# First weights loaded as rows and transposed by TensorE, x transposes placed among value steps

**Profile.** The page is one execution under the profiler, slowest core; times in us unless marked ns, Lnnn a source line. Parts: engine busy times, 40 slices in busy tenths (PEclk is TensorE's granted clock), DMA queues, the critical chain, the costliest instruction groups (busy, mean ns, idle before and its releaser), DMA issues.

```text
span 910.8 us, 17336 instructions
## 1 busy us (share of the span) xinstructions
PE 883.3 (97%) x5072; PEld 780.7 (86%) x5072; DVE 649.5 (71%) x1259; ACT 441.3 (48%) x1221; POOL 494.3 (54%) x442
## 2 busy tenths in 40 slices
PE   7788999999999999999999999999999999999888
PEld 6677989889898989889898988989898988989766
DVE  5877868677676867767686867767686876768574
ACT  4645625454453535354462545455353545446632
POOL 2237546556564656565564655656464655555940
PEclk9799999999999999999999999999999999999889
DMA  9443655352626344362725435262724435253302
GB/s 253 75 94 76 117 92 95 66 93 66 106 52 122 68 84 91 61 98 69 115 52 104 86 71 97 60 102 52 132 58 90 90 63 92 72 113 93 82 12 82
DMA packets 422786, 79.57 MB, mean 87 GB/s; under 512 B 405616, under 2 KB 409712, under 8 KB 422768
## 3 DMA queue, kind: packets, MB, share of 16 engines
q1 hardware_dynamic: 422768, 79.34, 44.3%
HBM read 60.43 MB, written 18.87 MB: 87 GB/s over the span
## 4 chain that ended last, share of the span: by engine, by line
PE 90%; DVE 4%; ACT 2%; POOL 2%; issue 1%; SPq 1%; DMA 0%; DVEq 0%; ACTq 0%; POOLq 0%
PE bank L796 76%; PE bank L825 6%; PE bank L826 6%; PE bank L787 1%; SPq L325 0%; ACT xT L570 0%; POOL wvT L452 0%; POOL pT L464 0%; DVE acc L1273 0%; DVE stats L1288 0%; POOL acc L538 0%; DMA raw<-in_ctx 0%; DVE neg_max L1021 0%; ACT qkT L570 0%; DVE found_max L1018 0%
## 5 line engine op out<-in xcount | busy, mean ns | idle before, releaser
L796 PE MATMUL bank<-wvT,ctxT 128*128 128x256 f32 x1536 | 187.2, 283 | 0.2 <-DVE attn_sum L1038 0.2
L796 PEld LDWEIGHTS bank<-wvT,ctxT 128*128 128x128 f32 x1536 | 185.6, 192 | 0.5 <-DVE attn_sum L1038 0.4
L796 PE MATMUL bank<-xT,wqT 128*128 128x512 f32 x768 | 180.8, 391 | 1.5 <-POOL wkT L452 1.5
L796 PE MATMUL bank<-ctxT,wkT 128*128 128x512 f32 x768 | 180.2, 390 | 0.0
L796 PEld LDWEIGHTS bank<-ctxT,wkT 128*128 128x128 f32 x768 | 144.7, 189 | 30.1
L796 PEld LDWEIGHTS bank<-xT,wqT 128*128 128x128 f32 x768 | 143.6, 189 | 30.9 <-DVE scores_area L1012 1.7
L796 PE MATMUL bank<-woT,attnT 128*128 128x512 f32 x720 | 166.2, 390 | 0.0
L991 DVE TENSOR_TENSOR qkT<-bank,qkT 128x512 fp32r<-128x512 f32 x128 | 86.2, 683 | 100.6 <-ACT qkT L570 100.6
L796 PEld LDWEIGHTS bank<-woT,attnT 128*128 128x128 f32 x720 | 134.2, 188 | 27.2
L613 ACT ACTIVATE scores_area<-scores_area,neg_max 128x128 f32<-128x128 f32 x256 | 99.5, 390 | 40.5 <-DVE neg_max L1021 40.4
L570 ACT ACTIVATE qkT<-bank 128x512 fp32r<-128x512 f32 x128 | 75.7, 592 | 81.8 <-PE bank L796 79.2
(11 more groups left out here) (80 smaller groups left out, 1322.9 us busy)
## 6 DMA issues: line engine op xcount, KB each, us to landing
blocked_probs<-rows SPq DMA_DIRECT2D x64, 256.0 KB, 2.0
pT_f<-blocked_probs SPq DMA_DIRECT2D x256, 64.0 KB, 2.6
raw<-in_L_xattn_w_k SPq DMA_DIRECT2D x64, 128.0 KB, 3.1
raw<-in_L_xattn_w_v SPq DMA_DIRECT2D x64, 128.0 KB, 3.0
raw<-in_L_xattn_w_q SPq DMA_DIRECT2D x64, 128.0 KB, 3.1
raw<-in_L_xattn_w_out SPq DMA_DIRECT2D x128, 64.0 KB, 2.4
acc<-in_x SPq DMA_DIRECT2D x4, 512.0 KB, 5.7
pos<-in_L_xattn_position_bias SPq DMA_DIRECT2D x16, 128.0 KB, 2.2
```

The lines of the kernel that those rows point to most:

```text
L796: last = nc.tensor.matmul(bank, stationary[s], moving[t], start=(m == 0), stop=(m == n - 1))
```

**Old kernel.**

| what | before |
|---|---|
| time, median of 3 runs (range) | 912.04 us (911.14 to 912.67) |
| the profiled execution: time, span | 912.59 us, 910.8 us |
| PE busy | 883.3 us (97%) |
| DVE, ACT, POOL busy | 649.5, 441.3, 494.3 us |
| first matmul of the loop | 68.17 us from the span's start |
| granted TensorE clock, mean | 0.984 |

**Reference program.**

```python
# x, ctx: (8, 128, 512); heads H = 32 of DH = 128; w_q, w_k, w_v: (4096, 512); w_out: (512, 4096)
h = rmsnorm(layernorm(x), ln_weight)            # per row of 512
q, k, v = h @ w_q.T, ctx @ w_k.T, ctx @ w_v.T   # split in 32 heads
p = softmax(where(mask, q @ k.T + position_bias, -inf))
a = layernorm(x) + (p @ v) @ w_out.T
x = x + tanh(g_xattn) * a
y = layernorm(x) @ (w_ffn * scale).T + bias
out = x + tanh(g_ffn) * y
```

**Modification.** The first head pair's weights of K, V and Q (and V of pair 1) are loaded as plain rows of 2 KB and transposed by TensorE as steps of their own (WK, WV, WQ), evacuated as the ctx transposes are; eight of the ten prologue units go. ctx comes in five loads, behind the first K weights, on the same queue. The second head's K rows and the Q rows follow. The x transposes stand among value and projection steps, and each row block of x has its own buffer; VectorE weighs the odd row blocks, and ScalarE (normalizing and scaling at once) and GpSimd (times the ln weight) the even ones. All other weights are loaded in blocks as before.

```diff
-    PROLOGUE = ([("CT", b) for b in range(B)] + [("K", 0, 0), ("K", 0, 1), ("V", 0), ("V", 1), ("V", 2)]
-                + [("XT", b) for b in range(B)]
-                + [("Q", 0, 0), ("Q", 0, 1)] + quarters("S", 0) + [("V", 3)]
-                + [("Q", 1, 0), ("Q", 1, 1), ("K", 1, 0), ("K", 1, 1)] + quarters("S", 1))
+    PROLOGUE = ([("WK", 0, 0)] + [("CT", b) for b in range(4)] + [("K", 0, 0)] + [("CT", b) for b in range(4, B)]
+                + [("WV", 0, 0), ("WV", 1, 0), ("K", 0, 1), ("V", 0), ("V", 1), ("V", 2), ("XT", 0), ("XT", 1),
+                   ("WQ", 0, 0), ("V", 3), ("XT", 2), ("XT", 3), ("WK", 1, 0), ("XT", 4), ("XT", 5), ("Q", 0, 0),
+                   ("XT", 6), ("XT", 7), ("Q", 0, 1)]
+                + quarters("S", 0)
+                + [("WQ", 1, 0), ("K", 1, 0), ("WV", 0, 1), ("Q", 1, 0), ("WV", 1, 1), ("Q", 1, 1), ("K", 1, 1)]
+                + quarters("S", 1))
...
-    PROLOGUE_UNITS = [("TK", 0, 0), ("TV", 0, 0), ("TV", 1, 0), ("TQ", 0, 0), ("TK", 1, 0), ("TQ", 1, 0),
-                      ("TQ", 0, 1), ("TK", 0, 1), ("TV", 0, 1), ("TV", 1, 1)]
+    PROLOGUE_UNITS = [("TQ", 0, 1), ("TK", 0, 1)]
...
-        ctx_tile = [scores_area[:, b, :] for b in range(4)] + [raw[:, n, :] for n in (6, 7, 0, 1)]
+        ctx_tiles = [scores_area[:, 0:1, :], scores_area[:, 1:2, :], scores_area[:, 2:4, :], raw[:, 6:8, :],
+                     raw[:, 0:2, :]]
+        ctx_batches = [(0, 1), (1, 2), (2, 4), (4, 6), (6, 8)]
+        x_tile = ([scores_area[:, b, :] for b in range(4)] + [rows[:, 0, :], rows[:, 1, :]]
+                  + [raw[:, 6, :], raw[:, 7, :]])
...
+        def raw_rows(kind, s):
+
+            return raw[:, {"WQ": 0, "WK": 2, "WV": 4}[kind] + s, :]
...
-            for b in range(B):
-                sp.dma_start(ctx_tile[b], ctx_rows[b]).then_inc(ctx_landed[b], 16)
-                if b == 3:
-                    load_k(0)
-            load_v(0)
+            def load_rows(kind, heads, pair, landed):
+                w = {"WQ": w_q, "WK": w_k, "WV": w_v}[kind]
+                for s in heads:
+                    first = (2 * pair + s) * P
+                    sp.dma_start(raw_rows(kind, s), w[first:first + P]).then_inc(landed, 16)
+
+            load_rows("WK", [0], 0, row_weights_landed["K0"])
+            for n, (b, end) in enumerate(ctx_batches):
+                sp.dma_start(ctx_tiles[n], ctx_rows[b:end].rearrange("b p d -> p b d")).then_inc(ctx_landed[n], 16)
+            load_rows("WV", [0, 1], 0, row_weights_landed["V"])
             for j in range(B // 2):
                 sp.dma_start(acc[:, 2 * j:2 * j + 2, :],
                              x[2 * j:2 * j + 2].rearrange("b p d -> p b d")).then_inc(x_landed[j], 16)
-            sp.dma_start(ln_row, ln_weight.partition_broadcast(P)).then_inc(ln_landed, 16)
-
+                if j == 1:
+                    sp.dma_start(ln_row, ln_weight.partition_broadcast(P)).then_inc(ln_landed, 16)
             sp.wait_ge(bank_full, pro.done(("CT", 7)))
-            load_q(0)
+            load_rows("WQ", [0, 1], 0, row_weights_landed["Q"])
+            load_rows("WK", [1], 0, row_weights_landed["K1"])
             sp.dma_start(mask_u8[:, :, :], mask.rearrange("b q k -> q b k")).then_inc(mask_landed, 16)
             sp.dma_start(pos[:, :, :], pos_pairs[0]).then_inc(pos_landed, 16)
             sp.dma_start(gates[:, 0:1], g_xattn.partition_broadcast(P)).then_inc(gates_landed, 16)
             sp.dma_start(gates[:, 1:2], g_ffn.partition_broadcast(P)).then_inc(gates_landed, 16)
             sp.dma_start(scale_col[:, :], w_ffn_scale.partition_broadcast(P)).then_inc(scale_landed, 16)
+            sp.wait_ge(bank_full, pro.done(("WV", 1, 0)))
+            load_rows("WV", [0, 1], 1, next_wv_landed)
+            sp.wait_ge(bank_full, pro.done(("WK", 1, 0)))
+            load_k(1)
+            sp.wait_ge(bank_full, pro.done(("XT", 7)))
...
-            for unit in (("TK", 0, 0), ("TV", 0, 0), ("TV", 1, 0), ("TQ", 0, 0)):
-                weight_lo(pro_units, unit)
+            def weigh_even_row(b):
+                pool.wait_ge(even_row_scaled, b // 2 + 1)
+                nc.gpsimd.tensor_tensor(x_tile[b], x_tile[b], ln_row, ALU.mult).then_inc(even_row_ready, 1)
+
+            pool.wait_ge(ln_landed, 16)
+            weigh_even_row(0)
+            weigh_even_row(2)
+            weigh_even_row(4)
+            weigh_even_row(6)
             pool.wait_ge(mask_ready, 1)
-
-            pool.wait_ge(bank_full, pro.done(("CT", 7)))
+            pool.wait_ge(bank_full, pro.done(("XT", 7)))
             add_bias_and_mask(0, 16, pro.done(("CT", 0)))
-
-            weight_lo(pro_units, ("TK", 1, 0))
-            weight_lo(pro_units, ("TQ", 1, 0))
             add_bias_and_mask(1, 16, pro.done(("S", 0, 3)))
...
+            def scale_even_row(b):
+                act.wait_ge(rms_ready, 2 * (b // HB) + 2)
+                nc.scalar.activation(x_tile[b], acc[:, b, :], ACT.Identity, scale=rms_scale[:, b:b + 1],
+                                     bias=rms_shift[:, b:b + 1]).then_inc(even_row_scaled, 1)
...
             pe.wait_ge(ident_ready, 1)
-            for b in range(B):
-                pe.wait_ge(ctx_landed[b], 16)
-                transpose_chunks(banks[pro.bank(("CT", b))],
-                                 lambda c: ctx_tile[b][:, c * P:(c + 1) * P]).then_inc(bank_full, 1)
-
-            pe.wait_ge(w_ready, pro_units.done(("TK", 0, 0)))
-
-            project(pro, ("K", 0, 0), 0, ("CT", 3))
-            project(pro, ("K", 0, 1), 0, ("CT", 7))
-            pe.wait_ge(w_ready, pro_units.done(("TV", 1, 0)))
+            def transpose_ctx(n):
+                b, end = ctx_batches[n]
+                pe.wait_ge(ctx_landed[n], 16)
+                for k in range(end - b):
+                    step = ("CT", b + k)
+                    if b >= 4:
+                        pe.wait_ge(evacuated, pro.fillable(step))
+                    transpose_chunks(banks[pro.bank(step)],
+                                     lambda c: ctx_tiles[n][:, k, c * P:(c + 1) * P]).then_inc(bank_full, 1)
 
             def transpose_x(b):
                 pe.wait_ge(evacuated, pro.fillable(("XT", b)))
-                pe.wait_ge(ln_rows_ready, b + 1)
+                if b % 2 == 0:
+                    pe.wait_ge(even_row_ready, b // 2 + 1)
+                else:
+                    pe.wait_ge(odd_row_ready, b // 2 + 1)
                 transpose_chunks(banks[pro.bank(("XT", b))],
-                                 lambda c: rows[:, b % 2, c * P:(c + 1) * P]).then_inc(bank_full, 1)
-
-            for j in range(3):
-                values(pro, j, 0)
-            for b in range(B):
-                transpose_x(b)
-            pe.wait_ge(w_ready, pro_units.done(("TQ", 0, 0)))
-
+                                 lambda c: x_tile[b][:, c * P:(c + 1) * P]).then_inc(bank_full, 1)
+
+            def transpose_rows(step, landed):
+                pe.wait_ge(evacuated, pro.fillable(step))
+                pe.wait_ge(*landed)
+                transpose_chunks(banks[pro.bank(step)],
+                                 lambda c: raw_rows(step[0], step[1])[:, c * P:(c + 1) * P]).then_inc(bank_full, 1)
+
+            transpose_rows(("WK", 0, 0), (row_weights_landed["K0"], 16))
+            for n in range(3):
+                transpose_ctx(n)
+            project(pro, ("K", 0, 0), 0, ("WK", 0, 0), ("CT", 3))
+            for n in range(3, 5):
+                transpose_ctx(n)
+            transpose_rows(("WV", 0, 0), (row_weights_landed["V"], 32))
+            transpose_rows(("WV", 1, 0), (row_weights_landed["V"], 32))
+            project(pro, ("K", 0, 1), 0, ("CT", 7))
+            values(pro, 0, 0, ("WV", 1, 0))
+            values(pro, 1, 0)
+            values(pro, 2, 0)
+            transpose_x(0)
+            transpose_x(1)
+            transpose_rows(("WQ", 0, 0), (row_weights_landed["Q"], 32))
+            values(pro, 3, 0)
+            transpose_x(2)
+            transpose_x(3)
+            transpose_rows(("WK", 1, 0), (row_weights_landed["K1"], 16))
+            transpose_x(4)
+            transpose_x(5)
             project(pro, ("Q", 0, 0), 0, ("XT", 3))
+            transpose_x(6)
+            transpose_x(7)
             project(pro, ("Q", 0, 1), 0, ("XT", 7))
             for j in range(B // 2):
-
                 scores(pro, 0, j)
-            values(pro, 3, 0)
-            pe.wait_ge(w_ready, pro_units.done(("TQ", 1, 0)))
-            project(pro, ("Q", 1, 0), 0, ("S", 0, 1))
-            project(pro, ("Q", 1, 1), 0, ("S", 0, 3))
-            project(pro, ("K", 1, 0), 0)
+            transpose_rows(("WQ", 1, 0), (row_weights_landed["Q"], 32))
+            project(pro, ("K", 1, 0), 0, ("WK", 1, 0))
+            transpose_rows(("WV", 0, 1), (next_wv_landed, 32))
+            project(pro, ("Q", 1, 0), 0, ("WQ", 1, 0))
+            transpose_rows(("WV", 1, 1), (next_wv_landed, 32))
+            project(pro, ("Q", 1, 1), 0)
             project(pro, ("K", 1, 1), 0)
```

(190 more changed lines are left out.)

20 lines of the change are left out of this document (8 added, 12 removed).

**Estimate beforehand.** The prediction took TensorE, busy 97% of the span, to bound the kernel. Its terms, -1 - 4 + 2 - 2.5 = -5.5 us, took 912.0 us to 906.5 us, range 902.5 to 911.5.

**Effect.** Slower: a run takes 0.67% more time than it did.

| what | before | after |
|---|---|---|
| time, median of 6 runs each (range) | 912.77 us (911.14 to 913.27) | 918.56 us (916.51 to 920.42) |
| ratio, 95% interval | | 1.0067 [1.0056, 1.0078] |
| the profiled execution: time, span | 912.59, 910.8 us | 919.36, 917.6 us |
| PE busy | 883.3 us | 885.5 us |
| first product of the loop | 68.17 us | 73.90 us |

What follows compares the result with a forecast made beforehand.

Steps and rivals of the forecast that it cites:

- TensorE bounds the kernel: Whole kernel: TensorE is busy 97% of the span; the change acts in the first 68.17 us and first loop pass.
- The start: Up to the end of the first three value steps: about 1 us earlier, despite three added TensorE transposes.
- the wait of 2.10 us for ctx: At the start: TensorE waited 2.10 us for ctx behind the first K weights, which came in small blocks.
- The x stretch: From 28.84 to about 41.5 us, where TensorE mostly waits for VectorE's weighing of x: 4 us saved, not more.
- Four weighings: In the x stretch: four weighings of x go to GpSimd, taking about 3 us off VectorE.
- mostly waits: From 28.84 to about 41.5 us: TensorE mostly waits, since each x transpose waits for VectorE's weighing of 0.77 us.
- Three weight transposes behind the first scores: Behind the x stretch: three more weight transposes stand in TensorE's own order, 2 us added.
- the wait for GpSimd at the loop's start: At the loop's start: TensorE's wait of 1.50 us for GpSimd stays.
- The first pass of the loop: First loop pass: TensorE's 2.72 us wait for the K eviction shrinks, 2.5 us saved.
- The two value weight units: First loop pass: VectorE was behind two value weight units, released by GpSimd; they are gone, 2.5 us saved.
- The way to a slower end: VectorE's order and even rows' longer ScalarE-GpSimd path keep the x stretch long: about 915.5 us; slower: 0.09.
- the eight added transposes: In the slower case: eight added transposes of 0.61 to 1.09 us, some 6 us, against 2.5 us saved in the loop.

**Why the prediction was wrong.**

The main cause of the loss is VectorE's order in the prologue. The change puts the row statistics of x behind the eviction of the second K step (an eviction takes a TensorE result out of its PSUM bank, the low part by VectorE), and the first K step ahead of the last four ctx transposes. VectorE then sits idle for 5.16 and 2.54 us while TensorE makes the two K steps, and starts the statistics at 24.24 us instead of 18.92; all x rows, and so the Q steps, come late. With the statistics and the work that hangs on them moved up into that idle time, the changed kernel took 912.56 us instead of 918.56, level with the kernel before (ratio 0.9993 [0.998, 1.0005]). With the first four statistics alone moved back in the kernel before, it took 915.33 us (ratio 1.0026 [1.0014, 1.0037]).

The order decides between slower and level. That the change does not win even with the statistics early has other reasons: in that run's profile the 6.1 us saved between the value steps and the first scores stand against 2.4 us lost up to the start of the value steps, about 2 us between the first scores and the loop, and 2.2 us in the first pass.

Point by point:

- That TensorE bounds the kernel and the change acts only in the prologue and the first pass was right: from the second pass to the end the profiles have 786.2 us before and 785.0 after.
- The start, up to the end of the first three value steps, was put at 1 us earlier: it missed. The first value step began at 22.80 us instead of 20.20. The K steps did begin 2.2 us earlier (11.70 against 13.89), and the wait of 2.10 us for ctx did go. But TensorE now waits 1.41 and 1.18 us for evictions of ctx, and 2.8 us of transposes and the second of these waits lie between the two K steps. Three profiles with the same code up to there have 20.36, 22.80 and 23.63 us, so the size is uncertain by that much: ctx landed at different times, and the first K step took 3.03, 4.44 and 4.90 us. None is earlier than the profile before.
- The x stretch, from the end of the third value step to the first scores, was put at 4 us shorter: this is the step that failed most. With all four value steps counted on both sides, it took about 21.4 us before (18.47 and 2.89) and 22.48 after. Four weighings did leave VectorE and a value step did stand in the gaps, but the prediction counted VectorE's work and not when it could begin. With the statistics early the same stretch took 15.27 us, 6.1 us less than before: the saving was there, and the order of one engine hid it. That TensorE "mostly waits" in this stretch was also read too strongly from the rows: it was busy for 5.89 of the 10 us from 30 to 40 us, in part because its clock was low (0.63).
- The late start cost twice. In the 2.55 us for which TensorE waited, its granted clock fell from 1.00 to 0.50, and the first Q step took 5.49 us instead of 3.0. With that wait filled by repeated transposes and VectorE left as it was, the kernel took 915.99 us, 2.6 us less. So of the 6.0 us an estimated 2.6 came by the clock, which the prediction did not price.
- Three weight transposes behind the first scores were put at 2 us added: about 2.0 us came, but otherwise composed, so that the size was right by luck. The transposes take 0.35 us each, 1.05 in all. A wait of 1.62 us for the eviction of the Q weights, which VectorE does behind the score additions, was not foreseen, and the wait for GpSimd at the loop's start, said to stay at 1.50 us, gave way to one of 0.22 us. The remaining 0.6 us lie in small gaps and slightly longer steps.
- The first pass of the loop was put at 2.5 us shorter: it took 58.7 us instead of 56.4. The two value weight units that VectorE was said to wait behind are gone, and yet it reaches the loop's first weights 10.55 us after the loop's start (84.45) where it took 9.43 before (77.60), since they stand behind the probabilities of head 1. VectorE waits 2.70 us for ScalarE's exponentials there, which stand behind the transposed probabilities of head 0. TensorE's wait grew from 2.72 to 3.67 us, the clock fell again, and the next Q steps took 6.82 us instead of 5.62. The second part varies: in the kernel with the statistics early the wait was 4.97 us and those Q steps took 5.63, for the same 58.6 us. That this chain sets the pass was read from the trace and not tested by a run that shortens it, so this cause stays open.
- The way to a slower end that the prediction named began with this very order of VectorE, and had the direction; its time, 915.5 us, rested on the eight added transposes as the cost. With each of them done twice the kernel took 914.88 us, 3.7 us less and not more. In that run the clock did not fall ahead of the first Q step, and it is also not slower than the 915.99 us of the run with the filled wait. So the transposes were not the main cost.

**What to carry to other kernels.**

When work moves between engines that run fixed orders, count for each engine when it can start its next chain, not only how much it has to do: an instruction that waits holds back all behind it, also those whose data landed long ago. Put independent work, here the statistics, ahead of the instruction that waits. And look at the granted clock behind each new wait of TensorE: here a wait of 2.55 us cost another 2.5 us in the step behind it in one profile, and 1.4 us in another.

**What the runs showed of the hardware.**

Transposes kept TensorE's clock up. With the wait ahead of the first Q step filled, TensorE did nothing but transposes from 35.4 to 40.5 us, and the clock stayed at 1.00 until and through the Q step (3.02 us), where it fell to 0.50 without them. The Trainium skill, page "TensorE: Matmul & The Clock Gate", section "Part 4: PE-mode transpose", says that transposes don't count as busy time of TensorE in the same way and do not bring the full clock. By that rule the Q step would have stayed at about 5.49 us; this measurement differs and decides for this case. It shows only that they hold a clock that is up; that they raise a low one is not shown. The same page of the Trainium skill, section "HAM oscillation — how this bites in real kernels", says that a wait between stages can throttle the clock, so that each stage starts slow; that, the trace of the changed kernel agrees with (3.0 against 5.49 us).

Some of VectorE's tiny instructions take far longer while GpSimd works on a large tile. VectorE's timeline in the changed kernel has the same 128 x 4 operation twice, and GpSimd's has a tile of 128 x 1024 around the second:

```profile
57.67 0.17 DVE L1095 TENSOR_SCALAR neg_max<-found_max 128x4 f32<-128x4 f32 x1
...
59.91 1.55 DVE L1095 TENSOR_SCALAR neg_max<-found_max 128x4 f32<-128x4 f32 x1
...
81.85 0.18 DVE L1130 RECIPROCAL recips<-safe_sums 128x4 f32<-128x4 f32 x1
```

```profile
59.30 2.14 POOL L468 TENSOR_TENSOR scores_area<-mask_add,pos 128x1024 f32<-128x1024 bf16 x1 [5.33 <-DVE scores_area L1086]
```

The second ends at 61.46 us, when GpSimd's does (61.44). The 1.93 us for the sums ahead of the first pass's weights (0.16 elsewhere) lies beside such a tile too. It is not so for all: the reciprocal at 81.85 us took its usual 0.18 us while GpSimd worked on two tiles of 128 x 512 (81.74 to 83.78). That GpSimd is the cause is read from the times alone.
